# Flamingo block: sums of the second cross attention split into half precision parts by GpSimd, and summed over the partitions by TensorE

## The diff under test

GpSimd keeps one accumulator in place of two. After the last tile of a unit it copies the accumulator to half precision and subtracts that copy from it into a second half precision tile. TensorE's "sum" job waits for these two and makes two half precision matmuls for each head, into the same PSUM column, in place of one in single precision. The column of ones becomes half precision.

```diff
-        sums = sb("x1_sums", [128, 2, UNIT * S])
+        sums = sb("x1_sums", [128, UNIT * S])
+        sum_parts = sb("x1_sum_parts", [128, 2, 2, UNIT * S], F16)
...
-                        dst, src = sums[0:ROWS[t], unit, :], probs[0:ROWS[t], s % RING, :]
+                        dst, src = sums[0:ROWS[t], :], probs[0:ROWS[t], s % RING, :]
                         if t == 0:
-
-                            pool.wait_ge(sem("x1_sums_used"), 2 * b + unit + 1)
-                            wait_apart(pool, sem("pool_waits"))
                             ins = pool.tensor_copy(dst, src)
                         else:
                             pool.wait_ge(sem("x1_sums_done"), STEPS * b + s + RING)
                             ins = pool.tensor_tensor(dst, dst, src, ALU.add)
                         ins.then_inc(sem("x1_sums_done"), 1)
+                        if t == TT - 1:
+
+                            pool.wait_ge(sem("x1_sums_done"), STEPS * b + s + 1 + RING)
+                            pool.wait_ge(sem("x1_sums_used"), 2 * b + unit + 1)
+                            wait_apart(pool, sem("pool_waits"))
+                            pool.tensor_copy(sum_parts[0:ROWS[0], unit, 0, :], sums[0:ROWS[0], :]).then_inc(sem("x1_sums_split"), 1)
+                            pool.wait_ge(sem("x1_sums_split"), 2 * (2 * b + unit) + 1)
+                            pool.tensor_tensor(sum_parts[0:ROWS[0], unit, 1, :], sums[0:ROWS[0], :], sum_parts[0:ROWS[0], unit, 0, :],
+                                               ALU.subtract).then_inc(sem("x1_sums_split"), 1)
+                            pool.wait_ge(sem("x1_sums_split"), 2 * (2 * b + unit) + 2)
...
-                        pe.wait_ge(sem("x1_sums_done"), STEPS * n + TT * (unit + 1) + RING)
+                        pe.wait_ge(sem("x1_sums_split"), 2 * (2 * n + unit) + 2)
                         for h in range(UNIT):
-                            ins = nc.tensor.matmul(bank[0:S, h:h + 1], sums[0:ROWS[0], unit, h * S:(h + 1) * S],
-                                                   ones[0:ROWS[0], :], start=True, stop=True)
+                            for part in range(2):
+                                ins = nc.tensor.matmul(bank[0:S, h:h + 1],
+                                                       sum_parts[0:ROWS[0], unit, part, h * S:(h + 1) * S],
+                                                       ones[0:ROWS[0], :], start=(part == 0), stop=(part == 1),
+                                                       skip_group_check=True)
...
-        core.ones = core.sb("x1_ones", [128, 1])
+        core.ones = core.sb("x1_ones", [128, 1], F16)
```

## The computation

```python
def _L1_xattn_ref(query, key, value, mask, Wq, Wk, Wv, Wo):
    ...
    logits = jnp.einsum('...ihj,...khj->...hik', q, k) * scale
    neg_inf = jnp.where(mask, jnp.float32(0.0), -jnp.inf)
    logits = logits + neg_inf[..., None, :, :]
    probs = jax.nn.softmax(logits, axis=-1)
    out = jnp.einsum('...hij,...jhk->...ihk', probs, v)
...
x = x + jnp.tanh(g_xattn[1]) * _L1_xattn_ref(_layernorm(x, axis=-1), ctx_1024, ctx_1024, mask_BxSxS2_bf1, L1_xattn_Wq, L1_xattn_Wk, L1_xattn_Wv, L1_xattn_Wo)
```

## Baseline

| what | before |
|---|---|
| time, median of 3 | 1298.97 us (1298.92 to 1299.12) |
| the profiled execution's own time | 1296.43 us |
| its span | 1294.7 us |
| busy: TensorE (PE) | 1115.7 us (86%) |
| busy: VectorE (DVE) | 926.0 us (72%) |
| busy: ScalarE (ACT) | 672.1 us (52%) |
| busy: GpSimd (POOL) | 521.9 us (40%) |
| mean granted TensorE clock | 0.936 of full speed |

### Profiler output for the unedited kernel

How to read it: one execution, slowest core, us unless ns; L and a number is a source line. 1 busy time by engine, 2 the same in 40 slices (tenths; PEclk the granted TensorE clock), 3 DMA queues, 4 the chain that set the end, 5 groups by cost and what they waited for, 6 DMA issues and landing times. The chain is left out here.

```text
span 1294.7 us, 24337 instructions
## 1 busy us (share of the span) xinstructions
PE 1115.7 (86%) x9402; PEld 745.2 (58%) x9402; DVE 926.0 (72%) x2056; ACT 672.1 (52%) x866; POOL 521.9 (40%) x342
## 2 busy tenths in 40 slices
PE   2867789998889556589999999999999999988697
PEld 1543455555555344266676666666667666667354
DVE  5857567776665453777788888777878877749566
ACT  1232466666667322046666566666656666640485
POOL 6106643224430010045565655555555555660000
PEclk9997799999999788589999999999999999989699
DMA  6003334444323051000100101010010100001030
GB/s 122 2 2 93 97 104 121 138 137 113 90 73 109 1 133 33 0 6 1 51 1 3 49 1 51 1 51 2 2 50 1 47 2 1 1 2 66 28 140 13
DMA packets 69432, 62.76 MB, mean 48 GB/s; under 512 B 29156, under 2 KB 54716, under 8 KB 69188
## 3 DMA queue, kind: packets, MB, share of 16 engines
q1 hardware_dynamic: 67708, 60.59, 16.9%
q10 hardware_dynamic: 1608, 0.62, 0.2%
HBM read 35.16 MB, written 16.46 MB: 40 GB/s over the span
## 5 line engine op out<-in xcount | busy, mean ns | idle before, releaser
L1334 POOL TENSOR_TENSOR x_sums<-x_sums,x_probs 120x800 f32<-120x800 f32 (+1 forms) x176 | 334.2, 1899 | 207.3 <-DVE x_probs_low L1541 206.5
L1470 ACT ACTIVATE x_probs<-psum,x_boost 120x800 f32<-120x800 f32 (+1 forms) x192 | 178.1, 927 | 231.3 <-PE psum L1417 231.3
L1512 DVE CUSTOM_DVE_ANT_0 x_junk<-psum,x_masked 100x480 f16<-100x480 f32 (+1 forms) x384 | 250.2, 658 | 50.2 <-PE psum L1354 39.0
L1541 DVE TENSOR_TENSOR x_probs_low<-x_probs,x_probs_high 120x800 f16<-120x800 f32 (+1 forms) x192 | 224.6, 1170 | 35.9 <-ACT x_probs_high L1476 33.7
L1381 PE MATMUL psum<-x_probs_high,context 120*128 120x400 f16 (+1 forms) x768 | 246.1, 333 | 1.6 <-DVE x_probs_low L1541 1.6
L948 ACT ACTIVATE x_probs<-psum 120x800 f32<-120x800 f32 (+1 forms) x192 | 157.0, 839 | 101.9 <-PE psum L872 95.8
L1000 DVE TENSOR_REDUCE x_max<-psum 128x1 f32<-128x480 f32 (+1 forms) x312 | 178.7, 649 | 23.3 <-PE psum L833 21.7
L1476 ACT ACTIVATE x_probs_high<-x_probs 120x800 f16<-120x800 f32 (+1 forms) x192 | 167.1, 870 | 6.2
L1354 PE MATMUL psum<-context_turned_high,x_queries_high 128*100 128x480 f16 (+1 forms) x384 | 144.2, 382 | 7.5 <-DVE x_max L1512 6.6
L1381 PE MATMUL psum<-x_probs_low,context 120*128 120x400 f16 (+1 forms) x384 | 127.4, 332 | 0.0
L833 PE MATMUL psum<-x_keys_high,x_queries_blocks 128*128 128x480 f16 (+1 forms) x312 | 109.9, 386 | 6.8 <-DVEq L997 5.0
(11 more groups left out here) (227 smaller groups left out, 1636.4 us busy)
## 6 DMA issues: line engine op xcount, KB each, us to landing
x_keys<-x_keys_high SPq DMA_DIRECT2D x64, 90.2 KB, 2.1
x_expert<-in_L_ffn_w SPq DMA_DIRECT2D x16, 256.0 KB, 5.6
expert_parts<-x_expert_halves SPq DMA_DIRECT2D x8, 512.0 KB, 6.6
expert_weights<-expert_parts SPq DMA_DIRECT2D x8, 512.0 KB, 5.1
context<-in_ctx SPq DMA_DIRECT2D x8, 480.0 KB
tile_parts<-x_tile_halves SPq DMA_DIRECT2D x16, 240.0 KB
context<-tile_parts SPq DMA_DIRECT2D x16, 240.0 KB
x_keys<-x_keys_low SPq DMA_DIRECT2D x32, 90.2 KB, 2.2
```

Of the source, the lines that this page charges most:

```text
L1334: ins = pool.tensor_tensor(dst, dst, src, ALU.add)
L1470: nc.scalar.activation(halves(probs[0:r, s % RING, :], HALF), ps[0:r, 2 * (s % 2):2 * (s % 2) + 2, 0:HALF], ACT.Exp, bias=boost[0:r, 0:1], ...
L1512: nc.vector.tensor_tensor_reduce(junk[:, scratch, 0:w], bank[0:S, 0:w], masked[0:S, u, o:o + w], 1.0, -3.0e38, ALU.add, ALU.max, mx[:, a, ...
L1541: nc.vector.tensor_tensor(plow[0:r, s % HALF_RING, :], probs[0:r, s % RING, :], phigh[0:r, s % HALF_RING, :], ALU.subtract).then_inc(sem(" ...
```

## Forecast, written ahead of the run

TensorE nearly always busy, VectorE hardly less; 1.6 us lost less 0.6 us gained a unit, 15 us over 15 units, plus 2 us at the last sum, less smoothing: about 15 us slower, 1314 us, range 1294 to 1324 us.

## Measured

New time over old: 0.9941, so faster.

The changed kernel takes 1290.95 us in the median of 5 runs (1288.79 to 1293.4), the kernel before 1298.92 us beside it (1298.05 to 1299.12): a ratio of 0.9941, with a 95% interval of 0.9924 to 0.9958. It is some 8 us faster (by the interval 5 to 10 us); the prediction was 1314 us, slower.

What follows compares the result with a forecast made beforehand.

Steps and rivals of the forecast that it cites:

- TensorE is the limit there, and the job gives back about 0.6 us a unit: Sum job on TensorE's path, 1.43 us to the next scores: half precision matmuls save about 0.6 us a unit, 9 us over 16.
- The pitch: Time per record in TensorE's sum job: 0.05 to 0.06 us for 16 half precision matmuls instead of 0.09 us.
- GpSimd is done in time for the sum job inside the units: GpSimd's copy and subtraction after a unit's last add: parts ready near 825.3 us, ahead of the sum job at 827.90 us.
- The new subtraction blocks VectorE's probs_low for 1.6 us in each unit, and the sum job comes as much later: GpSimd's subtraction, near 823.4 to 825.3 us, covers VectorE's at 823.30 us: 1.6 us delay, net loss 1.0 us a unit.
- VectorE always gives way: VectorE nearly stands while GpSimd works on two operands: its subtraction takes 1.70 us instead of 0.99 us, GpSimd's add keeps 1.88 us.
- VectorE's idle time behind the sum job doesn't help: VectorE runs back to back until the maximum the sum job waits for; its 1.56 us of idle time comes only after.
- The last sum costs 2 us more: Last sum already waits for GpSimd: two more operations, about 2.9 us, less 1 us of faster matmuls, add 2 us.

## Review

### Why the prediction was wrong

The forecast was 1314 us, slower, from a gain of 0.6 us a unit on TensorE, a loss of 1.6 us a unit on VectorE, and 2 us more at the end. Measured was 1290.95 us against 1298.92 us, ratio 0.9941.

**The main cause of the measured outcome is TensorE's shorter sum job.** The job that sums a unit's exponentials over the partitions stands on TensorE's path, and 16 half precision matmuls take 0.76 us to the next scores, 8 single precision ones 1.43 us. With this part alone the kernel took 1284.68 us against 1296.96 us (ratio 0.9894). With GpSimd's split alone it took 1299.82 us (1.0017). Inside the units the split costs next to nothing, because the VectorE instruction that can't run beside it starts 0.18 us earlier: over 13 distances between sum jobs the changed kernel takes 481.89 us, the one with the matmuls alone 481.41 us, the one before 491.74 us. At the end the split does cost: from the 14th sum job to the first matmul behind the attention it is 69.47 us in place of 64.82 us with the matmuls alone.

Point by point, with a sum job's distance to the next one as the measure of a unit:

- *TensorE is the limit there, and the job gives back about 0.6 us a unit.* Right: 0.67 us a unit, and the distances between sum jobs shrank by 0.66 us with that part alone. The pitch was estimated at 0.05 to 0.06 us; 0.76 us over 16 matmuls is 0.048 us, just under it.
- *GpSimd is done in time for the sum job inside the units.* Right: TensorE waited for GpSimd at the last two sum jobs only.
- *The new subtraction blocks VectorE's probs_low for 1.6 us in each unit, and the sum job comes as much later.* (probs_low is VectorE's own subtraction, which makes the low half precision part of the exponentials.) This step failed. The place of the collision was right to 0.1 us, but the loser was not. The forecast had seen only collisions in which GpSimd was the first, and took from them that VectorE always gives way. Here VectorE was 0.18 us ahead and kept its 0.99 us, and GpSimd's subtraction took 2.38 us in place of 1.70 us. Ahead of the sum job that costs TensorE nothing: the job waits for VectorE's maximum for 0.18 us as before. When GpSimd's copy was shortened so that its subtraction started 0.16 us ahead of VectorE, VectorE's instruction took 2.40 us (1.4 us more), GpSimd's 1.70 us, and the kernel 1312.92 us (1.0115). So the mechanism was there, and its sign hung on less than 0.2 us of order. That this kernel comes so near to the forecast 1314 us is in part luck: four distances with a granted clock of 0.96, which no one forecast, make 6.6 us of its time, and the blocked instruction made the distances 1.06 to 1.35 us longer, not 1.6 us. The forecast's own numbers held the warning: it put probs_low at 823.30 us and the subtraction at 823.4 us. The Trainium skill says it outright, in "SBUF — State Buffer", under "Who interferes with whom": "Issue order, not op shape, decides who blocks." By that rule the subtraction would have waited and the sum would have come out at a gain; the two orders measured at this place agree with it. One collision further on doesn't: there a GpSimd addition that started 0.24 us after a probs_low, while GpSimd's mask instruction still held it, ran first.
- *VectorE's idle time behind the sum job doesn't help.* Half right. It doesn't help what comes before the job, but it does take up what falls behind it. Once a batch (two units) GpSimd makes the additive mask, which before stretched the probs_low in front of the sum job to 2.05 us. The delayed GpSimd moved this collision behind the job. With the split alone this gave back most of 0.85 us a batch. The shorter sum job shortens that idle time: 1.56 us before, 0.99 us with the matmuls alone. In the changed kernel the moved collision no longer fits into it, and TensorE waited 0.69 us for VectorE there, six times in the profile. So inside the units the two parts' effects don't add: over the 13 distances the split alone gained 5.2 us (1.4 us of it the low clock of before), the matmuls alone 10.3 us, both together 9.85 us. The launch times can't show this: alone the parts make -12.3 and +2.9 us by the medians, together -8.0 us with an interval of 5 to 10 us.
- *The last sum costs 2 us more.* Right: the wait for GpSimd ahead of the last job grew from 2.64 to 5.46 us (2.8 us, forecast 2.9), and the job up to the next matmul shrank from 3.36 to 2.08 us (1.3 us, forecast 1). From the 15th sum job to the first matmul behind the attention it took 34.32 us in place of 32.89 us, 1.4 us more although the 15th job itself is 0.6 us shorter, so 2.0 us.
- *Missing from the forecast:* the last sum job but one also waits for GpSimd, 1.42 us. No side jobs for a next unit fill TensorE's steps there, and these are shorter. The distance ahead of it grew by 0.92 us.

The sum by the two profiles: 13 x 0.65 us gained, 1.4 us of clock that only the profile of before lost, 0.9 and 1.4 us lost at the two last jobs, 0.2 us gained ahead of the first sum job: 7.7 us, and the spans differ by 7.6 us.

### What to carry to other kernels

Where instructions of two engines can't run beside each other, the duration of the blocked one says nothing of who will be blocked next time: put the two start times beside each other, and treat a forecast that hangs on 0.1 to 0.2 us of order as two cases with a chance each, not as one. A column sum moves one column for each matmul and loads 100 columns of weights for it, so its time is read per weight load and not per column moved: here 16 half precision loads with their matmuls took 0.76 us, 8 single precision ones 1.43 us, and the half precision parts were cheaper at twice the number of matmuls, because an engine off the path made them. And look at the last rounds of a pipeline by themselves: work that is hidden inside is open there.

### What the runs showed of the hardware

- Of two instructions that each read two SBUF tiles on VectorE and GpSimd, the one that started first ran undisturbed where neither engine was held already, with as little as 0.16 to 0.18 us between them. In one order VectorE took 0.99 us and GpSimd 2.38 us, in the other GpSimd took 1.70 us and VectorE 2.40 us.
- A waiting VectorE instruction can be held by two GpSimd instructions in a row. A probs_low that started 0.27 us ahead of the end of the mask's work by the trace took 2.96 us: it outlasted the rest of the mask's work and a GpSimd addition of 1.87 us that started later than it did.
- A half precision column sum on 100 columns of weights went at 0.048 us a matmul (0.76 us for 16), a single precision one at 0.18 us a matmul (1.43 us for 8), both at a granted clock of 1.00: nearly four to one.
